# Two banks for the scores and one for the transposed scores in a fused attention and feed-forward block

**Trace summary.** The page is one execution under the profiler, slowest core; times in us unless marked ns, Lnnn a source line. Parts: engine busy times, 40 slices in busy tenths (PEclk is TensorE's granted clock), DMA queues, the critical chain, the costliest instruction groups (busy, mean ns, idle before and its releaser), DMA issues.

```text
span 2771.4 us, 59031 instructions
## 1 busy us (share of the span) xinstructions
PE 2267.8 (82%) x18354; PEld 1829.4 (66%) x18354; DVE 2110.4 (76%) x4210; ACT 1137.7 (41%) x2707; POOL 1132.7 (41%) x1480
## 2 busy tenths in 40 slices
PE   2478888889878888888888888888887888978986
PEld 2356767667667676676766766666766766766765
DVE  7267887778778687787777778777877778778786
ACT  1244444444434443443444444443443434434431
POOL 0234344444434444434434434443443434434432
PEclk6678988999989899889998889998988889889988
DMA  2553443444344344344344344344344344344310
GB/s 70 113 101 72 93 91 83 83 93 83 80 89 87 72 97 89 69 93 84 78 91 89 73 90 89 79 88 85 84 84 84 79 84 90 78 84 90 79 28 12
DMA packets 206546, 227.00 MB, mean 82 GB/s; under 512 B 27072, under 2 KB 193728, under 8 KB 193984
## 3 DMA queue, kind: packets, MB, share of 16 engines
q1 hardware_dynamic: 206272, 223.36, 39.0%
HBM read 154.60 MB, written 67.11 MB: 80 GB/s over the span
## 4 chain that ended last, share of the span: by engine, by line
PE 50%; DMA 16%; issue 12%; DVE 9%; SPq 7%; POOL 4%; ACT 2%; DVEq 1%; POOLq 0%; ACTq 0%
PE ring L841 32%; DMA ks<-k_scr 10%; DMA x_in<-in_x_dram 6%; SPq L360 5%; PE ring L923 4%; PE pv_bank L948 4%; PE s_bank L900 4%; PE st_bank L935 3%; PE ring L873 2%; SPq L356 2%; POOL kf L435 2%; PE ring L860 2%; POOL h L448 1%; DVE qh_v L644 1%; DVE mneg L738 1%
## 5 line engine op out<-in xcount | busy, mean ns | idle before, releaser
L841 PE MATMUL ring<-wguT,xqT 128*128 128x512 f32 (+1 forms) x2304 | 645.6, 419 | 2.3 <-DVE xqT L650 2.3
L738 DVE TENSOR_REDUCE mneg<-s_bank 128x4 f32<-128x512 f32 x512 | 349.6, 683 | 209.0 <-PE s_bank L900 116.9
L841 PEld LDWEIGHTS ring<-wguT,xqT 128*128 128x128 f32 x2304 | 436.8, 206 | 88.4 <-issue 26.0
L558 ACT ACTIVATE pr<-st_bank 128x512 f32<-128x512 f32 x512 | 306.2, 598 | 395.2 <-PE st_bank L935 395.2
L496 POOL TENSOR_TENSOR h<-u_t,yh 128x256 f32<-128x256 f32 (+1 forms) x384 | 308.7, 810 | 384.7 <-DVE u_t L723 380.7
L900 PE MATMUL s_bank<-ks,qs 96*128 96x128 bf16 x2048 | 227.6, 240 | 200.4 <-DMA ks<-k_scr 176.5
L841 PE MATMUL ring<-wdT,hqT 128*128 128x256 f32 (+1 forms) x2304 | 347.0, 301 | 3.3 <-DVE hqT L650 3.3
L841 PEld LDWEIGHTS ring<-wdT,hqT 128*128 128x128 f32 (+1 forms) x2304 | 306.5, 200 | 23.3 <-DVE hqT L650 4.4
L900 PEld LDWEIGHTS s_bank<-ks,qs 96*128 96x128 bf16 x2048 | 131.2, 107 | 288.3 <-issue 183.1
L587 ACT ACTIVATE tanh_t<-ring 128x256 f32<-128x256 f32 (+1 forms) x384 | 140.8, 367 | 326.6 <-PE ring L841 319.9
L935 PE MATMUL st_bank<-qs,ks 99*128 99x128 bf16 x2048 | 216.8, 232 | 68.5 <-issue 64.4
(11 more groups left out here) (117 smaller groups left out, 4394.7 us busy)
## 6 DMA issues: line engine op xcount, KB each, us to landing
ks<-k_scr SPq DMA_DIRECT2D x384, 128.0 KB, 7.3
q_scr<-qparts SPq DMA_DIRECT2D x384, 64.0 KB
k_scr<-kparts SPq DMA_DIRECT2D x384, 64.0 KB
qs<-q_scr SPq DMA_DIRECT2D x64, 384.0 KB, 4.5
x_in<-in_x_dram SPq DMA_DIRECT2D x64, 256.0 KB, 8.2
c_in<-in_ctx_dram SPq DMA_DIRECT2D x64, 256.0 KB, 8.3
qs<-q_scr SPq DMA_DIRECT2D x64, 256.0 KB, 5.3
xr<-in_x_dram SPq DMA_DIRECT2D x64, 256.0 KB, 2.8
```

The lines of the kernel that those rows point to most:

```text
L558: nc.scalar.activation(pr[:, s % 2], st_bank[:, s % 2].rearrange("p (h t) -> p h t", h=4), ACT.Exp)\
L738: dve.tensor_reduce(mneg[:, b, 4 * (j % 4):4 * (j % 4) + 4], s_bank[:].rearrange("p (h t) -> p h t", h=4), AX.X, ALU.max, negate=True).the ...
L841: ins = pe.matmul(dst, lhs[a][k], rhs[b][k], start=(k == 0 and i == 0), stop=(k == n - 1 and i == 2))
```

**Old kernel.**

| | before |
|---|---|
| time, median of 3 (lowest to highest) | 2758.84 us (2743.1 to 2776.68) |
| the profiled execution's own time, and its span | 2773.18 us, 2771.4 us |
| busy: TensorE matmuls, VectorE | 2267.8 us (82%), 2110.4 us (76%) |
| busy: ScalarE, GpSimd | 1137.7 us (41%), 1132.7 us (41%) |
| mean granted TensorE clock | 0.872 |
| TensorE idle before L900 until keys arrive | 176.5 us |
| chain that ended last, by engine | TensorE 50%, DMA 16%, issue 12%, VectorE 9%, SyncE queue 7% |

**Reference program.**

```python
def reference(x, ctx_1024, g_xattn, g_ffn, ...):
    # _L0_xattn_ref(query, key, value, ...)
    Q = query @ W_q.T + b_q; K = key @ W_k.T + b_k; V = value @ W_v.T + b_v   # split into 16 heads
    scores = jnp.einsum('bhqd,bhkd->bhqk', Q, K) / jnp.sqrt(jnp.float32(D_K))
    weights = jax.nn.softmax(scores, axis=-1)
    attn = jnp.einsum('bhqk,bhkd->bhqd', weights, V)
    return attn @ W_o.T + b_o
    # _L0_ffn_ref(x, ...): fp4_linear quantises both operands
    gate = fp4_linear(x, w_gate); y = fp4_linear(x, w_up)
    return fp4_linear(jax.nn.silu(gate) * y, w_down)

    x = x + jnp.tanh(g_xattn[0]) * _L0_xattn_ref(_layernorm(x), ctx_1024, ctx_1024, ...)
    x = x + jnp.tanh(g_ffn[0]) * _L0_ffn_ref(_layernorm(x), ...)
    return x
```

**Patch.** The score tile becomes two banks and quad j goes to bank j mod 2; the transposed scores get one bank for all quads. The transposed maxima always go to the second score bank, and their own wait for the latest reduction is gone. A score quad waits for the reduction two quads back in place of the one before it; a quad of transposed scores waits for the exponential of the one before it in place of two back. PSUM use stays at eight banks.

```diff
@@ -59,8 +59,8 @@
             return ctx.enter_context(nc.semaphore(name))
 
 
-        s_bank = ctx.enter_context(nc.psum_tensor("s_bank", [P, 512], F32))
-        st_bank = ctx.enter_context(nc.psum_tensor("st_bank", [P, 2, 512], F32))
+        s_bank = ctx.enter_context(nc.psum_tensor("s_bank", [P, 2, 512], F32))
+        st_bank = ctx.enter_context(nc.psum_tensor("st_bank", [P, 512], F32))
         pv_bank = ctx.enter_context(nc.psum_tensor("pv_bank", [P, 512], F32))
         ring = ctx.enter_context(nc.psum_tensor("ring", [P, 4, 512], F32))
 
@@ -545,7 +545,7 @@
             def take_mT(g, b):
                 act.wait_ge(mT_ps, 2 * g + b + 1)
                 wait_from(act, mrow_in[b], 16 * g)
-                nc.scalar.activation(mT[0:MAX_ROWS * HEADS, b, :], s_bank[0:MAX_ROWS * HEADS, 0:SEQ // 2].bitcast(BF16),
+                nc.scalar.activation(mT[0:MAX_ROWS * HEADS, b, :], s_bank[0:MAX_ROWS * HEADS, 1, 0:SEQ // 2].bitcast(BF16),
                                      ACT.Copy).then_inc(mT_ready, 1)
 
             def step(trip, p, live):
@@ -555,7 +555,7 @@
                         g = it - 3
                         act.wait_ge(st_ps, 8 * g + s + 1)
                         wait_from(act, pv_ps, 8 * g + s - 1)
-                        nc.scalar.activation(pr[:, s % 2], st_bank[:, s % 2].rearrange("p (h t) -> p h t", h=4), ACT.Exp)\
+                        nc.scalar.activation(pr[:, s % 2], st_bank[:].rearrange("p (h t) -> p h t", h=4), ACT.Exp)\
                             .then_inc(p_ready, 1)
                     if s == 0 and live(4):
                         take_oT(it - 4, 1)
@@ -735,7 +735,7 @@
                         g, b = it - off, j // 4
                         dve.wait_ge(s_ps, 8 * g + j + 1)
                         wait_from(dve, m_split, 4 * (2 * g + b - 1))
-                        dve.tensor_reduce(mneg[:, b, 4 * (j % 4):4 * (j % 4) + 4], s_bank[:].rearrange("p (h t) -> p h t", h=4),
+                        dve.tensor_reduce(mneg[:, b, 4 * (j % 4):4 * (j % 4) + 4], s_bank[:, j % 2].rearrange("p (h t) -> p h t", h=4),
                                           AX.X, ALU.max, negate=True).then_inc(max_ready, 1)
 
                     if s == 0:
@@ -873,11 +873,10 @@
                     ins = pe.transpose(bank(use)[:, q4 * P:(q4 + 1) * P], oT[:, b, q4, :], ident[:])
                 ins.then_inc(o_ps, 1)
 
-            def max_T(g, b, quads_before):
+            def max_T(g, b):
                 pe.wait_ge(m_split, 4 * (2 * g + b) + 4)
-                pe.wait_ge(max_ready, quads_before)
                 pe.sem_inc(passed["pe"], 1)
-                pe.transpose(s_bank[0:MAX_ROWS * HEADS, 0:SEQ // 2].bitcast(BF16), mparts[:, b].rearrange("p t h -> p (t h)"),
+                pe.transpose(s_bank[0:MAX_ROWS * HEADS, 1, 0:SEQ // 2].bitcast(BF16), mparts[:, b].rearrange("p t h -> p (t h)"),
                              identb[:]).then_inc(mT_ps, 1)
 
             def step(trip, p, live):
@@ -890,14 +889,14 @@
                         g, e, b = it - off, (p - off) % 2, j // 4
                         if j == 0:
                             pe.wait_ge(ops_loaded[e], OPS_LOADS * nth(trip, p, off) + OPS_LOADS)
-                        wait_from(pe, max_ready, 8 * g + j)
+                        wait_from(pe, max_ready, 8 * g + j - 1)
                         if s == 2:
                             wait_from(pe, mT_ready, 2 * (g - 1) + 2)
                         if s == 6:
                             pe.wait_ge(mT_ready, 2 * g + 1)
                         for i in range(4):
                             hd = 4 * (j % 4) + i
-                            ins = pe.matmul(s_bank[:, i * SEQ:(i + 1) * SEQ], qs[0:SCORE_ROWS, e, hd, b * SEQ:(b + 1) * SEQ],
+                            ins = pe.matmul(s_bank[:, j % 2, i * SEQ:(i + 1) * SEQ], qs[0:SCORE_ROWS, e, hd, b * SEQ:(b + 1) * SEQ],
                                             ks[0:SCORE_ROWS, e, hd, b * SEQ:(b + 1) * SEQ], start=True, stop=True)
                         ins.then_inc(s_ps, 1)
 
@@ -929,10 +928,10 @@
                         g, e, b = it - 3, (p - 3) % 2, s // 4
                         if s % 4 == 0:
                             pe.wait_ge(mrow_in[b], 16 * (g + 1))
-                        wait_from(pe, p_ready, 8 * g + s - 1)
+                        wait_from(pe, p_ready, 8 * g + s)
                         for i in range(4):
                             hd = 4 * (s % 4) + i
-                            ins = pe.matmul(st_bank[:, s % 2, i * SEQ:(i + 1) * SEQ],
+                            ins = pe.matmul(st_bank[:, i * SEQ:(i + 1) * SEQ],
                                             ks[0:SCORE_ROWS + MAX_ROWS, e, hd, b * SEQ:(b + 1) * SEQ],
                                             qs[0:SCORE_ROWS + MAX_ROWS, e, hd, b * SEQ:(b + 1) * SEQ], start=True, stop=True)
                         ins.then_inc(st_ps, 1)
@@ -970,7 +969,7 @@
                     if s == 2 and live(4):
                         heads_T(it - 4, 1, OT1, it)
                     if s == 2 and live(3):
-                        max_T(it - 3, 1, 8 * (it - 2) + 1 if live(2) else 8 * (it - 3) + 8)
+                        max_T(it - 3, 1)
                     if s == 2 and live(1):
                         pe.wait_ge(xnT_lo, it)
                         wait_bank(pe, QP, it)
@@ -996,7 +995,7 @@
                     if s == 6 and live(3):
                         heads_T(it - 3, 0, OT0, it)
                     if s == 6 and live(2):
-                        max_T(it - 2, 0, 8 * (it - 2) + 5)
+                        max_T(it - 2, 0)
                     if 2 <= s and live(5):
                         gate_up(s)
                     if s >= 5:
```

**Predicted.** The prediction took a cycle through TensorE and the fetch of keys as the bound. Savings of 22 to 38 us plus about 11 gave 33 to 49, less some lost to later waits: 37 us, to 2722 us, range 2692 to 2752.

**Effect.** Run time went down by 5.4%.

The changed kernel took 2611.28 us, median of four runs (2605.86 to 2630.36), against 2767.33 us for the kernel before on the same chip: a ratio of 0.946, 95% interval 0.938 to 0.955.

The account below looks back on a forecast made before the run.

Parts of the forecast that it names:

- a cycle through the fetch of keys: TensorE, whole iteration: waits between first scores and last transposed scores lengthen it; those outside only shorten the 176.5 us key wait.
- the price of the wait: Transposed maxima waiting for VectorE's reduction, 38.2 us in 34 waits: removal saves 0.57 to 1.0 of it, 22 to 38 us.
- The scores' freer order: Scores no longer waiting for the previous reduction, 21.9 us in 16 waits: half counted, about 11 us saved.
- The slack of the transposed scores: Single bank of transposed scores, waiting for the previous exponential: 1.5 us of slack in a tight place, so nothing counted.
- a late exponential: ScalarE finishing one exponential per group about 0.6 us late: 38 us, about 2797 us; slower by over 1% given 0.04.

**Why the prediction was wrong in size.**

The main cause of the gain is the removed wait of the transposed maxima for the newest reduction in slot 2. With that wait alone put back into the changed kernel it took 2759.87 us, 1.002 of the kernel before (0.998 to 1.006); without it, 2611.28 us. The wait itself was 38.2 us of idle TensorE before (51.7 us when put back); the larger part came through TensorE's clock. The same 18354 products took 114 us less of busy time after the change, and 110 us more again with the wait put back; the time at the low clock of 1.2 GHz was 711 us before, 425 us after and 667 us with the wait put back.

**The prediction had the place right.** It said that the iteration is a cycle through the fetch of keys, and that a wait between the first scores and the last transposed scores lengthens it, while one outside only shortens the wait for keys. The wait for keys stayed at 176 us, so none of the removed idle time went into a longer wait for keys.

**The step that failed is the price of the wait.** The prediction saw that the projection behind it ran at the low clock, 2.93 us against 1.68, and took the clock's own course as given: at worst it would rise at the same moment as before. So it priced each microsecond of wait saved at 0.57 to 1.0 us, and a change of the clock itself at nothing. The gain was about 156 / 38.2 = 4 us for each. Without the wait the clock rose earlier and was low for less time later. Take the ordinary iterations, 26 of the 52 that were timed, which neither hold the turn of the hardware loop nor stand right behind one. They spent 6.0 us at the low clock in their first 12 us before and 3.6 us after the change, and in the rest 2.1 and 0.5 us. A hint of this stood in the kernel before: the 9 ordinary iterations with more than 0.25 us of idling before the maxima took 41.59 us on average, and the other 17 took 39.10 (in part because they stand at other places of the loop). Three iterations of that kernel in a row, from first scores to first scores (busy us of each engine with instruction counts, then the granted clock, the DMA share and GB/s):

```profile
core 0: us, PE busy (x) PEld busy (x) DVE busy (x) ACT busy (x) POOL busy (x), PEclk, DMA share, GB/s
450.10:491.50 41.40, 35.55 (x286) 28.72 (x286) 32.12 (x65) 17.58 (x42) 18.36 (x23) 0.88 0.42 85
491.50:533.20 41.70, 35.72 (x287) 28.82 (x288) 32.04 (x65) 17.58 (x42) 18.21 (x23) 0.88 0.42 87
533.20:570.40 37.20, 32.78 (x286) 26.52 (x286) 32.06 (x65) 17.57 (x42) 17.00 (x23) 0.96 0.44 90
```

The third did the same 286 products in 2.9 us less busy time, at a clock of 0.96, and took 37.2 us. One thing that differs is in slot 2. From the timelines of the second and the third:

```profile
491.51 0.39 PE L900 MATMUL s_bank<-ks,qs 96*128 96x128 bf16 x4 [3.16 <-DMA ks<-k_scr]
...
494.34 0.68 DVE L738 TENSOR_REDUCE mneg<-s_bank 128x4 f32<-128x512 f32 x1
495.16 0.27 PE L880 MATMUL s_bank<-identb,mparts 128*48 128x128 bf16 x1 [0.60 <-DVE mneg L738]
...
533.18 0.61 PE L900 MATMUL s_bank<-ks,qs 96*128 96x128 bf16 x4 [3.65 <-DMA ks<-k_scr]
...
536.00 0.68 DVE L738 TENSOR_REDUCE mneg<-s_bank 128x4 f32<-128x512 f32 x1
536.83 0.22 PE L880 MATMUL s_bank<-identb,mparts 128*48 128x128 bf16 x1 [0.17 <-DVE mneg L738]
536.98 1.68 PE L841 MATMUL ring<-xnT,wqT 128*128 128x256 f32 x12
```

TensorE sat idle for 0.60 us before the maxima in the second and 0.17 us in the third. The wait for keys ahead of them differs too, 3.16 against 3.65 us, so the pair alone shows no cause; the kernel with the wait put back does. The clock by slices of 2 us, for the second iteration:

```profile
491.50:493.50 2.00, 1.99 (x21) 1.36 (x21) 1.35 (x5) 0.87 (x2) 0.00 (x0) 0.65 0.24 71
493.50:495.50 2.00, 1.40 (x9) 0.92 (x6) 2.00 (x9) 0.24 (x2) 1.67 (x2) 0.50 0.00 0
495.50:497.50 2.00, 2.00 (x10) 2.00 (x11) 1.59 (x3) 0.24 (x1) 1.63 (x1) 0.50 0.04 10
497.50:499.50 2.00, 2.00 (x12) 1.77 (x12) 0.72 (x2) 1.02 (x3) 0.00 (x0) 0.64 0.77 211
499.50:501.50 2.00, 2.00 (x21) 1.38 (x20) 0.41 (x1) 1.33 (x5) 1.16 (x1) 1.00 0.29 89
509.50:511.50 2.00, 0.28 (x3) 0.21 (x3) 1.50 (x3) 0.00 (x0) 2.00 (x3) 1.00 0.24 63
511.50:513.50 2.00, 2.00 (x19) 1.50 (x18) 0.81 (x2) 1.44 (x3) 1.67 (x6) 0.77 0.00 0
513.50:515.50 2.00, 2.00 (x9) 1.28 (x8) 1.24 (x5) 0.34 (x2) 1.74 (x3) 0.50 0.13 33
```

and for the third:

```profile
533.20:535.20 2.00, 2.00 (x16) 1.74 (x20) 1.63 (x7) 0.44 (x1) 0.00 (x0) 0.50 0.02 7
535.20:537.20 2.00, 1.83 (x15) 1.04 (x8) 1.85 (x5) 0.77 (x3) 1.95 (x2) 0.68 0.00 0
537.20:539.20 2.00, 2.00 (x18) 1.92 (x18) 1.85 (x4) 0.51 (x2) 0.09 (x1) 1.00 0.07 18
...
549.20:551.20 2.00, 0.31 (x3) 0.10 (x1) 1.75 (x4) 0.00 (x0) 2.00 (x3) 1.00 0.26 69
551.20:553.20 2.00, 1.90 (x19) 1.52 (x20) 0.60 (x1) 1.23 (x3) 1.59 (x7) 1.00 0.03 8
553.20:555.20 2.00, 2.00 (x24) 1.42 (x23) 1.81 (x7) 1.41 (x4) 1.90 (x3) 1.00 0.11 28
```

Behind the wait for keys the clock is low in both; in the third it is low from the first row, in the second it falls within it. With the longer pause of the maxima it stays at 0.50 past 497.5; with the short one it is at 1.00 from 537.2. And in the second iteration it falls again behind the 1.7 us pause in slot 4 (the row of 509.50), to 0.50 at 513.5, while in the third the like pause (the row of 549.20) leaves it at 1.00. The length of the pause alone does not sort the iterations: one that began at 655.27 had no more than 0.12 us of idling before its maxima, and it still took 41.51 us, its projection 2.93 us. What else decides was not shown. After the change an ordinary iteration is nearer to the third: 37.68 us on average, where it was 39.96. The Trainium skill, "TensorE: Matmul & The Clock Gate", section "What's actually happening", has it that the throttled state is the default and that activity releases it; these rows agree, with levels of 0.50 and 1.00.

**That idleness, not lateness, makes the wait dear was tested in the ordinary iterations.** With the wait put back and one otherwise useless product inside it, ordinary iterations took 38.37 us; with the product and no wait 38.33; with the bare wait 39.94. The maxima came later with the product than with the bare wait (3.92 us after the first scores against 3.58), so lateness can't be what made the bare wait dear. The whole kernel with wait and product took 2711.92 us, 0.988 of the kernel before (0.982 to 0.994), where the bare wait gave 1.002. In the iteration behind each turn of the loop the product hardly helped (41.61 us against 41.99 with the bare wait): 1.83 us of the wait stayed open there. The traces split the cost of the bare wait behind a turn, 4.38 us, into 2.58 us of idling and 2.08 us of longer busy time, less a little idling saved elsewhere. So the clock is part of it there too, but that idleness and not lateness brings it was tested only for the ordinary iterations, which carry 59 of some 154 us. Nor was it shown why the second fall of the clock, in slot 4, goes with the first being longer.

**The scores' freer order was given 11 us and is worth nothing that can be measured.** With the scores' wait for the previous reduction alone put back the kernel took 2617.26 us, a ratio of 0.951 (0.945 to 0.958) against 0.946 (0.938 to 0.955). The prediction counted half of their 21.9 us by a guess. Put back, they were 27.9 us in 28, and 15.0 us of that stood right before the first scores of a group, beside the wait for keys, which was 10.7 us shorter. By the prediction's own rule waits there bring nothing.

**The slack of the transposed scores was read rightly.** The prediction counted nothing for their single bank, on 1.5 us of slack; the waits for an exponential came to 0.4 us in the whole run. That a late exponential would make the kernel slower did not happen.

**What to carry to other kernels.**

Before a wait of TensorE is priced by its length, look at the granted clock around it and compare iterations of the same kernel that have the wait with ones that don't: here a wait that left TensorE idle for 0.12 to 1.03 us, 0.33 us on average, right behind a longer pause, cost 2.26 us per ordinary iteration. Where such a wait can't be removed, work inside it can bring back part of the cost, but watch what the extra instructions do elsewhere. A total that doesn't move may hide a gain and a new loss: group iterations by kind before a theory is dropped.

**What the runs showed of the hardware.**

Adding instructions to the loop had a price of its own. Eight small products per iteration raised the packets of the instruction queue from 170 to 183 and brought a second pause of TensorE at each turn of the loop: 61.7 us in 12, longest 6.1 us, with the maxima's wait in place, and 45.1 us in 12 without it. Without that wait the 13 iterations with a turn grew from 41.14 to 46.40 us, with it from 44.06 to 46.95. One product per iteration raised the packets to 182 without that pause. So the packets alone don't predict it; what does was not tried.
